# Cross-attention block with MLP: MLP bias by full-depth matmuls, down product woven into the up product, mix completed in PSUM, four matmuls ahead of the first scores

## The diff under test

The MLP's bias row is loaded into all 128 partitions and put into each bank by a matmul with the identity (128 deep), where it was a matmul of one row with a row of ones. The last stretch of fill has 5 matmuls where it had 7. The transposes of the MLP's activations and the down product's chunks are placed between the up product's chunks, and the down product takes all passes of a chunk that need its high part ahead of those that need its low part. In the mix, the second term is added in place, in PSUM, and the low part is taken from there; TensorE's next head outputs wait for the low part where they waited for the sum. Four fill matmuls stand between `q_times_k(0)` and `scores(0)`.

```diff
--- before.py
+++ after.py
@@ -69,7 +69,7 @@
 LAST = LAYERS * PAIRS
 
 
-START_FILL, QUERY_FILL, KEY_FILL = 11, 4, (2, 0, 2, 2, 0, 5, 0, 7)
+START_FILL, QUERY_FILL, G_FILL, KEY_FILL = 11, 4, 4, (2, 0, 2, 2, 0, 5, 0, 5)
 
 
 UP_CHUNKS, UP_W = 4, F // 4
@@ -192,7 +192,7 @@
         probs = cT_raw[:].rearrange("q (h t) -> q h t", h=2)
         xn = result = xT_raw
 
-        spread, mix_sum, v_add, mix_full = (c_raw[:, i * 2 * QN:(i + 1) * 2 * QN].rearrange("p (a q) -> p a q", a=2) for i in range(4))
+        spread, mix_sum, v_add = (c_raw[:, i * 2 * QN:(i + 1) * 2 * QN].rearrange("p (a q) -> p a q", a=2) for i in range(3))
         last_v_add = cT_raw[:, 0:PW].rearrange("p (h q) -> p h q", h=2)
         last_x_ps = scores_ps[:, 0].rearrange("p (h s q) -> p h s q", h=2, s=2)
 
@@ -210,7 +210,7 @@
 
         h_full = q_rows[:].rearrange("p (c q) -> p c q", c=DC)
         gelu_full = c_raw
-        up_bias = pair_rows[0:1].rearrange("p n r w -> p (n r w)")[:, 0:F]
+        up_bias = pair_rows[:].rearrange("p n r w -> p (n r w)")[:, 0:F]
         ident, ones = sb("ident", [P, P]), sb("ones", [P, P])
         vd = sb("vd", [P, LAYERS, HEADS])
         softmax_stats = sb("softmax_stats", [QN, 8, 2, 2])
@@ -237,8 +237,8 @@
         chain, in_lo, cT_lo, vo_lo, cvo_lo, q_rows_ready, q_lo, g_lo, k_lo, lb_ready, shift_ready, probs_ready, wb_ready, t_lo, c_lo, first_term_ready, mix_ready, x_lo, x_added, stage_bias_used = (
             sem(s) for s in ("dve_chain", "in_lo", "cT_lo", "vo_lo", "cvo_lo", "q_rows_ready", "q_lo", "g_lo", "k_lo", "lb_ready", "shift_ready", "probs_ready", "wb_ready",
                              "t_lo", "c_lo", "first_term_ready", "mix_ready", "x_lo", "x_added", "stage_bias_used"))
-        warm_ready, var_ready, xn_ready, h_hi, h_full_ready, h_lo, gelu_lo, result_ready = (
-            sem(s) for s in ("warm_ready", "var_ready", "xn_ready", "h_hi", "h_full_ready", "h_lo", "gelu_lo", "result_ready"))
+        warm_ready, var_ready, xn_ready, h_hi, h_full_ready, h_lo, gelu_hi_dve, gelu_lo, result_ready = (
+            sem(s) for s in ("warm_ready", "var_ready", "xn_ready", "h_hi", "h_full_ready", "h_lo", "gelu_hi_dve", "gelu_lo", "result_ready"))
 
         q_done, qT_done, vo_done, cvo_done, g_done, k_done, s_done, t_done, bc_done, c_done, x_done, o_done, lnT_done, up_done, geluT_done, down_done = (
             sem(s) for s in ("q_done", "qT_done", "vo_done", "cvo_done", "g_done", "k_done", "s_done", "t_done", "bc_done", "c_done", "x_done", "o_done",
@@ -327,7 +327,7 @@
                 if n == UP_BLOCK - 3:
                     sp.wait_ge(q_rows_ready, UP_BLOCK - 1)
                     sp.wait_ge(products_ready, UP_BLOCK - 1)
-                    sp.dma_start(up_bias, up_bias_dram).then_inc(d_up_bias, 16)
+                    sp.dma_start(up_bias, up_bias_dram[0].partition_broadcast(P)).then_inc(d_up_bias, 16)
             sp.wait_ge(result_ready, 1)
             sp.dma_start(out_dram, result[:]).then_inc(d_out, 16)
             sp.wait_ge(d_out, 16)
@@ -759,15 +759,13 @@
 
             def mix_second(n):
 
-                if n > 1:
-                    dve.wait_ge(x_lo, n - 1)
                 dve.wait_ge(first_term_ready, n)
-                nc.vector.tensor_tensor(mix_full, x_of(n)[:, :, 1], mix_sum, ALU.add).then_inc(mix_ready, 1)
+                nc.vector.tensor_tensor(x_of(n)[:, :, 1], x_of(n)[:, :, 1], mix_sum, ALU.add).then_inc(mix_ready, 1)
 
             def mix_lo(n):
                 dve.wait_ge(mix_ready, n)
                 dve.wait_ge(x_hi, n)
-                nc.vector.tensor_tensor(mix_parts(n)[:, LO], mix_full, mix_parts(n)[:, HI].bitcast(F32), ALU.subtract).then_inc(x_lo, 1)
+                nc.vector.tensor_tensor(mix_parts(n)[:, LO], x_of(n)[:, :, 1], mix_parts(n)[:, HI].bitcast(F32), ALU.subtract).then_inc(x_lo, 1)
 
             def add_out(n):
                 dve.wait_ge(x_added, min(n, LAST - 1))
@@ -931,7 +929,8 @@
             dve.wait_ge(gelu_hi, 1)
             geluT_lo(0)
             dve.wait_ge(geluT_done, 2)
-            link(nc.vector.tensor_copy(geluS[:, HI, 2:4], geluT_ps[1]))
+            nc.vector.tensor_copy(geluS[:, HI, 2:4], geluT_ps[1]).then_inc(gelu_hi_dve, 1)
+            dve.wait_ge(gelu_hi_dve, 1)
             geluT_lo(1)
             for i in (2, 3):
                 dve.wait_ge(gelu_hi, i)
@@ -1101,7 +1100,7 @@
                 if n == LAST:
                     pe.wait_ge(exp_done, heads_before(LAST + 1))
                 elif n > 1:
-                    pe.wait_ge(mix_ready, n - 1)
+                    pe.wait_ge(x_lo, n - 1)
                 if layer_of(n)[1] == 0:
                     wait_bank_keys(layer_of(n)[0], X)
                 pe.wait_ge(c_lo, n)
@@ -1156,7 +1155,7 @@
                 pe.wait_ge(d_up_bias, 16)
                 pe.wait_ge(c_lo, UP_BLOCK - 1)
                 for i in range(UP_CHUNKS):
-                    nc.tensor.matmul(up_ps[i], ones[0:1], up_bias[:, i * UP_W:(i + 1) * UP_W], start=True, stop=False)
+                    nc.tensor.matmul(up_ps[i], ident[:], up_bias[:, i * UP_W:(i + 1) * UP_W], start=True, stop=False)
 
             def keep_clock(count, operand, bank):
 
@@ -1177,6 +1176,7 @@
             first_queries()
             keep_clock(QUERY_FILL, ones_columns, S1)
             q_times_k(0)
+            keep_clock(G_FILL, ones_columns, S1)
             scores(0, (0,))
             output_weights()
             transposes(0)
@@ -1270,21 +1270,31 @@
             for half in range(2):
                 pe.wait_ge(w_lo[half], UP_BLOCK)
             pe.wait_ge(h_hi, 2 * LAYERS + 2)
+            def down(i):
+                if i % 2 == 0:
+                    pe.wait_ge(w_lo[i // 2], DOWN_BLOCK)
+                pe.wait_ge(gelu_hi_dve if i == 1 else gelu_hi, (1, 1, 2, 3)[i])
+                for which in (HI, LO):
+                    if which == LO:
+                        pe.wait_ge(gelu_lo, i + 1)
+                    for f in (2 * i, 2 * i + 1):
+                        for s, t in PASSES:
+                            if s == which:
+                                ins = nc.tensor.matmul(out_ps, geluS[:, s, f], down_w(t, f), start=(f == 0 and (s, t) == PASSES[0]),
+                                                       stop=(f == FC - 1 and s == LO))
+                return ins
+
             up(0)
             up(1)
+            gelu_transposes(0)
             up(2)
-            gelu_transposes(0)
+            gelu_transposes(1)
             up(3)
+            gelu_transposes(2)
+            down(0)
+            gelu_transposes(3)
             for i in range(1, UP_CHUNKS):
-                gelu_transposes(i)
-            for f in range(FC):
-                if f % (FC // 2) == 0:
-                    pe.wait_ge(w_lo[2 * f // FC], DOWN_BLOCK)
-                if f % 2 == 0:
-                    pe.wait_ge(gelu_lo, f // 2 + 1)
-                for i, (s, t) in enumerate(PASSES):
-                    ins = nc.tensor.matmul(out_ps, geluS[:, s, f], down_w(t, f), start=(f == 0 and i == 0),
-                                           stop=(f == FC - 1 and i == len(PASSES) - 1))
+                ins = down(i)
             ins.then_inc(down_done, 1)
 
     return nc
```

## What the kernel has to compute

```python
def attention0(x, c):                       # one head of width 256
    q, k, v = x @ wq.T, c @ wk.T, c @ wv.T
    return x + alpha * (softmax(q @ k.T / sqrt(256)) @ v) @ wo.T

def attention(x, c, l):                     # l = 1, 2; 16 heads of width 128
    h = layer_norm(x, scale_l, offset_l)
    q, k, v = h @ wq + bq, c @ wk + bk, c @ wv + bv      # split into heads
    k, v = append(k, bias_k), append(v, bias_v)          # one more key and value
    return x + (softmax(q @ k.T / sqrt(128)) @ v) @ wo + bo

x = attention0(x, c); x = attention(x, c, 1); x = attention(x, c, 2)
h = layer_norm(x, ln_mlp_scale, ln_mlp_offset)
return x + gelu(h @ w_fc1 + b_fc1) @ w_fc2 + b_fc2        # 256 -> 1024 -> 256
```

## Baseline

| | us |
|---|---|
| median of 3 runs | 227.73 |
| lowest, highest | 226.53, 239.2 |
| the profiled execution | 227.65 |
| span of its slowest core, 5 | 226.1 |
| span of the other cores | 221.4 to 223.9 |

### Profiler output for the unedited kernel

How to read it: one execution, slowest core, us unless ns; L and a number is a source line. 1 busy time by engine, 2 the same in 40 slices (tenths; PEclk the granted TensorE clock), 3 DMA queues, 4 the chain that set the end, 5 groups by cost and what they waited for, 6 DMA issues and landing times.

```text
span 226.1 us, 5514 instructions; the slowest of 8 cores (221.4 to 226.1 us)
## 1 busy us (share of the span) xinstructions
PE 213.3 (94%) x1399; PEld 188.6 (83%) x1399; DVE 169.1 (75%) x380; ACT 144.8 (64%) x305; POOL 144.2 (64%) x222
## 2 busy tenths in 40 slices
PE   6779999899799999999999899999999999989995
PEld 5668878699688999999898678998898999968784
DVE  1363567989999979687937779999999968775432
ACT  4355685677668767677836656588778765754430
POOL 1044589979968976665960894468998866074410
PEclk9958999999999999999999999999999999999889
DMA  5999893277594353546200058816423022000000
GB/s 98 288 277 278 176 327 108 111 155 277 153 208 149 111 171 104 186 136 178 91 7 0 0 109 215 280 77 174 159 111 96 3 95 68 29 0 0 3 0 23
DMA packets 9247, 28.44 MB, mean 126 GB/s; under 512 B 1153, under 2 KB 1921, under 8 KB 9218
## 3 DMA queue, kind: packets, MB, share of 16 engines
q1 hardware_dynamic: 9218, 28.10, 42.8%
HBM read 27.96 MB, written 0.13 MB: 124 GB/s over the span
## 4 chain that ended last, share of the span: by engine, by line
PE 80%; DVE 6%; issue 4%; DMA 3%; ACT 2%; POOL 1%; SPq 1%; DVEq 0%; ACTq 0%; POOLq 0%
PE cmix_ps L1085 18%; PE scores_ps L953 16%; PE g_ps L953 7%; PE x_ps L1096 7%; PE pT_ps L1058 7%; PE q_bank L953 6%; PE pT_ps L953 5%; DMA cT_raw<-cT 3%; PE cmix_ps L953 3%; PE q_bank L1164 2%; PE x_ps L953 2%; PE pT_ps L1066 1%; PE pT_ps L1286 1%; PE q_bank L979 1%; DVE cT_raw L738 1%
## 5 line engine op out<-in xcount | busy, mean ns | idle before, releaser
L357 POOL TENSOR_TENSOR w_kq_parts<-raw_kq,w_kq_parts 128x256 fp32r<-128x256 f32 x72 | 51.4, 745 | 28.1 <-ACT w_kq_parts L465 27.4
L357 POOL TENSOR_TENSOR w_vo_parts<-raw_vo,w_vo_parts 128x256 fp32r<-128x256 f32 x72 | 53.7, 776 | 18.1 <-ACT w_vo_parts L465 17.4
L1085 PE MATMUL cmix_ps<-probsT,c_parts 128*128 128x256 f32 x384 | 50.1, 285 | 0.3
L1085 PEld LDWEIGHTS cmix_ps<-probsT,c_parts 128*128 128x128 f32 x384 | 47.5, 191 | 1.0 <-issue 0.8
L493 ACT ACTIVATE cT_raw<-scores_ps,softmax_stats 128x512 f32<-128x512 f32 x33 | 22.7, 691 | 12.4 <-DVE softmax_stats L725 9.4
L508 ACT ACTIVATE probsT<-pT_ps 128x512 fp32r<-128x512 f32 (+1 forms) x34 | 18.4, 584 | 12.8 <-PE pT_ps L1058 12.7
L716 DVE TENSOR_REDUCE softmax_stats<-scores_ps 128x1 f32<-128x512 f32 x33 | 22.5, 683 | 3.3 <-PE scores_ps L953 2.9
L1058 PE MATMUL pT_ps<-ident,cT_raw 128*128 128x128 f32 x132 | 20.0, 280 | 2.8 <-DVE x L775 1.3
L747 DVE TENSOR_TENSOR probsT<-pT_ps,probsT 128x512 fp32r<-128x512 f32 (+1 forms) x34 | 21.4, 667 | 1.5 <-ACT probsT L508 0.9
L1058 PEld LDWEIGHTS pT_ps<-ident,cT_raw 128*128 128x128 f32 x132 | 15.1, 143 | 6.6 <-issue 5.8
L953 PE MATMUL scores_ps<-cT_parts,gS 128*128 128x512 f32 x66 | 17.4, 415 | 2.4 <-DVE cT_parts L819 2.4
(11 more groups left out here) (166 smaller groups left out, 428.7 us busy)
## 6 DMA issues: line engine op xcount, KB each, us to landing
raw_vo<-weights SPq DMA_DIRECT2D x19, 512.0 KB, 3.4
raw_kq<-weights SPq DMA_DIRECT2D x18, 512.0 KB, 5.6
pair_rows_sb<-pair_rows SPq DMA_DIRECT2D x16, 384.0 KB, 5.1
raw_kq<-first_weights SPq DMA_DIRECT2D x2, 256.0 KB, 4.2
cT_raw<-cT SPq DMA_DIRECT2D x1, 512.0 KB, 7.8
c_raw<-c_rows SPq DMA_DIRECT2D x1, 512.0 KB, 10.5
stage_bias<-stage_bias_rows SPq DMA_DIRECT2D x3, 128.0 KB, 6.7
xT_raw<-xT SPq DMA_DIRECT2D x1, 128.0 KB, 3.1
```

What stands on the lines that cost most here:

```text
L357: ins = nc.gpsimd.tensor_tensor(wS[half][:, s, LO, at], raw[half][:, n % RAW_SLOTS, at], wS[half][:, s, HI, at].bitcast(F32), ALU.subtract)
L1085: ins = nc.tensor.matmul(cmix_ps[:, j], cS[:, s, c, j * P:(j + 1) * P], probsT[:, part, c], start=(c == 0 and (part, s) == (HI, LO)), stop ...
```

## Timing with the edit

New time over old: 0.9923, so faster.

| | before | after |
|---|---|---|
| median, us | 227.38 (21 runs) | 225.32 (21 runs) |
| lowest, us | 225.37 | 223.05 |
| ratio, 95% interval | | 0.9923 [0.9895, 0.995] |
| profiled execution, span of the slowest core, us | 226.1 | 222.2 |
| span of the other cores, us | 221.4 to 223.9 | 217.7 to 221.3 |

A forecast was written before the change was run, and what follows sets the result against it. TensorE (94% busy) was taken to bound the kernel; about 2.4 us of early clock plus 1.1 us at the end and in the mix gave about 3.5 us, so 224.2 us, range 221.0 to 227.5 us.

The forecast's parts named there:

- Step 1, the end: Before the up product: full-depth bias products hold the clock, five fills end earlier; 1.9 us, or 0.8 us where clock held.
- The sum for the time: Slowest core's time: about 2.4 us of early clock plus 1.1 us at the end and in the mix, about 3.5 us.
- Step 2, the mix: One low part held 2.46 us against GpSimd: reading PSUM ends that, the tiny addition may be held instead; 0.8 us.
- Step 3, the start: Before the first scores: four fill matmuls lift core 5's half clock; about 2.4 us, costing non-waiting cores about 0.3 us.
- The other side: Ahead of the up product: two fills fewer, TensorE idles, clock falls, half speed some 3 us; about 229 us, chance 0.05.

## Review

### Why the prediction was right in direction and mixed in its terms

The prediction was 224.2 us (221.0 to 227.5), 3.5 us faster; measured were 225.32 us and a ratio of 0.9923 [0.9895, 0.995], about 1.8 us of 227.4 us. Direction and range held; the gain is half of what was forecast, and its terms were wrong in three places. That the time lies only 1.1 us from the forecast is in part luck: a term of 2.4 us brought nothing, and the two others were put too low in the sum.

**The main cause.** On a median core two things are shorter. In layer 2 the stretch between the first and the last output addition fell from 55.6 to 53.8 us, and it fell by the same 1.8 us with the mix completed in PSUM alone: VectorE's low part no longer has two SBUF operands, so GpSimd's streamed subtractions don't hold it up (all 15 took 0.41 to 0.43 us on every core, where 0.42 to 2.46 us were seen before). Where another VectorE instruction was held in its place, the gain was lost again: layer 2 took 55.4 to 55.6 us on exactly the 6 of 24 cores on which an addition of 2 elements a partition was held for 1.81 to 1.94 us in it. Two semaphore waits changed together with the operands, and their share was not measured. At the end, the stretch from the last output addition to the store fell from 16.1 to 14.6 us, and to 14.9 us with the full-depth bias matmuls alone, because the granted clock stayed at 1.00. Part is given back: on 3 of 8 cores of the changed kernel's profiled execution the clock fell to half at 60 us, which made layer 1 1.3 to 2.6 us longer there, and one such core (222.2 us) was the slowest and set the time. It is so beyond the one trace: in all 16 compared executions of the changed kernel the slowest core had a mean clock of 0.984 to 0.992. Its 59 core spans with a mean clock below 0.998 have a median of 221.6 us, the 69 others 219.2 us; before, with two places to lose the clock, it was 223.0 us for 42 and 221.4 us for 30. In the traced execution the cores below 0.998 are the three that fell at 60 us.

**Step 1, the end: the mechanism was right, the size too large.** It said that full-depth bias products hold the clock and that, with five fills for seven, a core that had lost its clock gains 1.9 us, another 0.8 us. They measured 1.5 us and 0.3 to 0.4 us. The full depth alone brought 1.2 us; fewer fills and the weaving together brought 0.3 us, where the weaving alone had been put at 0.4 us. The two were not taken apart further.

The sum for the time then allowed 1.1 us for the end and the mix together, and did not say how that follows from 1.9 and 0.8 us; the stretches of a median core became shorter by 1.5 us at the end and by 2.2 us through the mix.

**Step 2, the mix: half right.** It said that one low part was held for 2.46 us by GpSimd, and that the tiny SBUF-only addition behind it may be held in its place, and gave 0.8 us. That hand-over took place just so: in the second pair the addition took 1.85 to 1.88 us on 5 of 8 cores. The term was mis-sized because it counted only that place. The low part was held in most pairs (median 0.84 us over the 8 cores before, 0.42 us after), and without that layer 2 lost 1.8 us and layer 1 behind its second pair 0.4 us: 2.2 us on a core that keeps its clock. Of the 1.5 us that layer 2 lost on core 0 with the mix alone, TensorE's recorded waits on VectorE's output addition and scaling are 1.0 us; the rest was not traced to single waits.

The Trainium skill, "SBUF — State Buffer", section "Who interferes with whom", says that a VectorE instruction with two SBUF inputs contends with a GpSimd instruction that reads SBUF, and one with at most one SBUF input does not, outside of VectorE's modes that use both ports. These traces agree: the same subtraction went from as much as 2.46 us to 0.43 us at most when one of its operands came from PSUM.

**Step 3, the start: wrong.** It took the slowest core of one execution, which had run at half clock from 12.6 us, and counted 2.4 us for lifting it to the level of the others. With the four fill matmuls alone the ratio was 1.0002 [0.9939, 1.0064], and the 0.3 us that they were to cost other cores did not show either (59.6 us to the first output addition, where 59.8 us). Such cores are few (5 of 40 in the traces without that fill), and when one is missing, another is the slowest for another reason: the slowest core lay 2.2 us above the median core before in the mean (224.7 and 222.5 us), and 2.6 us after (223.2 and 220.6 us).

**The other side.** It named a fall of the clock ahead of the up product, for want of two fills. All 8 cores had 1.00 there. The clock fell somewhere else, at 60 us, where the change made TensorE's waits closer together: before, on 5 of 8 cores, VectorE's held low part made TensorE wait 1.18 us in the middle of its queue, and then 0.34 and 0.42 us, within 4.1 us; after, also on 5 of 8, TensorE runs ahead through the output product and then waits 1.09, 0.57 and 0.42 us within 2.9 us for the held addition and what follows it. In the three traces with the mix in PSUM and the addition as it was, 5 cores lost their clock there, all among the 15 whose addition was held for 1.85 to 1.88 us; 10 of the 15 kept it. None fell among the 9 where it took 0.45 to 0.47 us, nor among the 8 where the sum was made of two additions of a per-partition scalar. With these, the ratio to the kernel before was 0.9786 [0.9682, 0.989] over three executions, and all 24 core spans kept a mean clock of 0.998 or more. That the closeness of the waits, not only the hold, is what lets the clock fall was argued from their order and not tested by itself; nor is it known why 10 of 15 cores with the same waits kept it.

### What to carry to other kernels

When an operation that another engine holds up is freed, look at the next operation of the same engine that has the same kind of operands: it inherits the hold, and it may be the one that matters. A bias put in by matmuls of one row can cost the clock of what follows: here it fell on 17 of 24 traced cores, and on none of 38 with matmuls of 128 rows and as many columns. A gain seen on one slow core of one execution isn't a gain in the time of the slowest of eight: compare the cores' medians and count how often such a core occurs before it is put in a sum. And a gain on most cores counts for little when the change gives some cores a new way to be late.

### What the runs showed of the hardware

- A VectorE addition of 2 elements a partition, both operands in SBUF, took 0.14 to 0.15 us free and, in the second pair of the changed kernel, either 0.46 to 0.47 us (3 of 8 cores) or 1.85 to 1.88 us (5 of 8). On the 3 cores it ended 0.02 us after the GpSimd instruction (0.75 us) that was under way as it began; on the 5 it did not get in between three of them in a row, and ended 0.02 us after the third. In other pairs it took values from 0.3 to 0.8 us and 1.2 to 1.9 us as well.
- An addition of a per-partition scalar to one element was never held: 201 to 217 ns in all 256 on 8 cores. The scaling of 512 elements by a per-partition scalar beside it did vary, 577 ns in the mean before and 641 ns after on the slowest core, and up to 1.49 us once the additions were made one element at a time.
- With bias matmuls of one partition of depth the clock fell behind them on 6 of 8 cores; with 128 and the same 256 columns, and nothing else changed, on none of 8.
